# Attention stage of a fused block: new order of the stages in each engine's step, merged deviations, padded norm input, whole weight pieces, no idle-time matmuls

### What is the reference?

```python
x = x + window_attention(layernorm_over_channels(x))   # 8 images, 192 channels, 16x16; 8x8 windows, 12 heads
#   q, k, v projections; softmax(q k / 4 + rel_pos_bias) v; output projection and its bias
t = tokens(x)                                          # 2048 tokens of 192
t = t + switch_ffn(layernorm(t))                       # 9 experts 192 -> 768 -> 192, erf-gelu
#   every token goes through expert 0 ("common"); it is mixed with the routed expert's result
x = from_tokens(t)
```

### Which lines change?

- The lists of stages are put in a new order on PE, ACT, DVE and POOL. On DVE `add_bias` and `row_max` go from lag 2 to lag 3 and `add_bias` is the first stage of a step; `weights_to_keys_0`, `weightsT_0` and `attended_to_channels` take a lag that is one larger; `odd_scores` is now the last of PE's list.
- The two inverse deviations of a step are computed by one pair of POOL instructions on two columns, first in the step, instead of two pairs on one column each.
- `x2`, the input of both norms, is stored as three blocks of 64 with one unused element behind each, and is read and written as 3 x 64.
- The weight pieces are no longer handled two at a time with scale and cast back to back: `scale_w1`, `cast_w1`, `scale_w2`, `cast_w2`, `split_w1` and `split_w2` are stages of their own with lags. Each step still has one piece of W1 and one of W2.
- `keep_busy`, three matmuls a step whose result nobody reads, is gone.

```diff
-        x2 = sbw("x2", [128, NT, C], F32)
+        x2_room = sbw("x2", [128, NT, XB, C // XB + 1], F32)
+        x2 = x2_room[:, :, :, 0:C // XB]
...
-        PE_PROGRAM = (("x_to_tokens", 0), ("project_values", 1), ("weights_to_keys_1", 4),
-                      ("output_projection", 5), ("xh_to_channels", 7), ("project", 1), ("even_scores", 2),
-                      ("attend", 4), ("odd_scores", 2), ("logits", 7), ("normed_to_channels", 0),
-                      ("weights_to_keys_0", 3), ("keep_busy", 1), ("attended_to_channels", 4))
-        ACT_PROGRAM = (("keep_x", 0), ("keep_attendedT", 5), ("keep_values_0", 1), ("split", 0),
-                       ("keep_queries", 1), ("keep_xhT", 7), ("exponentials", 3), ("xh_high", 6), ("split", 0),
-                       ("keep_normedT", 0), ("weightsT_0", 3))
-        DVE_PROGRAM = (("statistics_1", 0), ("keep_values_1", 1), ("weightsT_1", 4),
-                       ("residual", 5), ("xh", 6), ("normed", 0), ("head_blocks", 1), ("add_bias", 2),
-                       ("normalise", 4), ("keep_logits", 7), ("row_max", 2))
-        POOL_PROGRAM = (("rstd_1", 0), ("softmax_shift", 3), ("split", 0), ("rstd_2", 5), ("xh_low", 6),
-                        ("split", 0))
+        XH_LAG = 6
+        PE_PROGRAM = (("weights_to_keys_0", 4), ("x_to_tokens", 0), ("attended_to_channels", 5),
+                      ("weights_to_keys_1", 4), ("project_values", 1), ("xh_to_channels", 7),
+                      ("output_projection", 5), ("project", 1), ("attend", 4), ("even_scores", 2),
+                      ("normed_to_channels", 0), ("logits", 7), ("odd_scores", 2))
+        ACT_PROGRAM = (("keep_x", 0), ("keep_attendedT", 5), ("scale_w2", 1), ("keep_values_0", 1), ("cast_w1", 1),
+                       ("weightsT_0", 4), ("keep_xhT", 7), ("cast_w2", 1), ("xh_high", XH_LAG), ("keep_queries", 1),
+                       ("exponentials", 3), ("keep_normedT", 0), ("scale_w1", 0))
+        DVE_PROGRAM = (("add_bias", 3), ("statistics_1", 0), ("row_max", 3), ("keep_values_1", 1), ("weightsT_1", 4),
+                       ("xh", XH_LAG), ("normed", 0), ("residual", 5), ("normalise", 4), ("keep_logits", 7),
+                       ("head_blocks", 1))
+        POOL_PROGRAM = (("softmax_shift", 3), ("split_w1", 2), ("xh_low", 6), ("split_w2", 1))
...
+            def deviations(step):
+
+                norms = slice(0 if step < NT else 1, 2 if step >= XH_LAG else 1)
+                r = rstd[:, step % 2, norms]
+                if step < NT:
+                    pool.wait_ge(mv1, step + 1)
...
+                if step >= XH_LAG:
+                    pool.wait_ge(mv2, step - XH_LAG + 1)
...
+                pool.tensor_tensor(r, mv[:, step % 2, norms, 1], eps[:, norms], ALU.add).then_inc(shifted, 1)
+                pool.wait_ge(shifted, step + 1)
+                pool.tensor_tensor(r, r, minus_half[:, norms], ALU.pow).then_inc(rstd_ready, 1)
...
-                stages(step, POOL_PROGRAM, (rstd_1, softmax_shift, rstd_2, xh_low), split_low)
+                if step < NT + XH_LAG:
+                    deviations(step)
+                stages(step, POOL_PROGRAM, (softmax_shift, xh_low, split_w1, split_w2))
...
-                dve.tensor_scalar(xn[:, :], x2[:, t, :], mv[:, 0, t % 2, 0:1], rstd[:, 0, t % 2:t % 2 + 1],
+                dve.tensor_scalar(blocks(xn[:, :]), x2[:, t], mv[:, t % 2, 0, 0:1], rstd[:, t % 2, 0:1],
...
-            def keep_busy(t):
-
-                if t >= 3:
-                    pe.wait_ge(pT_kept[1], t - 2)
-                for _ in range(3):
-                    pe.matmul(p_t[1][:, :], ident16[:, :],
-                              ones16[:, :].unsqueeze(1).to_broadcast([128, 4, 128]), start=True, stop=True)
```

More of the change, by code:

```diff
@@ L45 @@
 XW = HW + C + TAIL
+XB = 3
 ONE = HW + C
@@ L63, in packed_transposes, with blocks @@
     return mm
+def blocks(ap):
+    return ap.rearrange("p (b c) -> p b c", b=XB)
 def to_windows(ap):
@@ L169, in attention @@
     lane, token1, spare = g["lane"], g["token1"], g["spare"]
-    ohc = g["ohc"]
+    ohc, x2_room = g["ohc"], g["x2_room"]
     b2s, pid, w1stage, w2stage = (g[n] for n in ("b2s", "pid", "w1stage", "w2stage"))
@@ L217, in attention @@
         rstd = sb("rstd", [128, 2, 2], F32)
-        minus_half = sb("minus_half", [128, 1], F32)
+        eps = sb("eps", [128, 2], F32)
+        minus_half = sb("minus_half", [128, 2], F32)
         mx = sb("mx", [128, 2, NH], F32)
@@ L242, in attention @@
         idx = [xhl[:, :, :].rearrange("p t c -> p (t c)")[:, 0:2 * HL * L].bitcast(I32),
-            x2[:, :, :].rearrange("p t c -> p (t c)")[:, NT * C - HL * L:NT * C].bitcast(I32)]
+            x2_room[:, :, :, :].rearrange("p t b c -> p (t b c)")[:, NT * C - HL * L:NT * C].bitcast(I32)]
         room = xhT[:, :, :, :].rearrange("p t b n -> p (t b n)").bitcast(F32)
@@ L317, in attention @@
         mv1 = sem("mv1")
-        rstd1a = sem("rstd1a")
-        rstd1 = sem("rstd1")
+        shifted = sem("shifted")
+        rstd_ready = sem("rstd_ready")
         xn_ready = sem("xn_ready")
@@ L344, in attention @@
         mv2 = sem("mv2")
-        rstd2a = sem("rstd2a")
-        rstd2 = sem("rstd2")
         xh_ready = sem("xh_ready")
@@ L368, in attention @@
+        POOL_PROGRAM = (("softmax_shift", 3), ("split_w1", 2), ("xh_low", 6), ("split_w2", 1))
         STEPS = NT + 1 + max(lag for program in (PE_PROGRAM, ACT_PROGRAM, DVE_PROGRAM, POOL_PROGRAM)
                              for _, lag in program)
-        QUARTERS = 4 * (NE - 1)
-        FIRST_SPLIT = 2
-        STEPS = max(STEPS, FIRST_SPLIT + QUARTERS // 2)
+        HALVES = 2 * (NE - 1)
+        FIRST_SPLIT = 1
+        STEPS = max(STEPS, FIRST_SPLIT + HALVES + max(lag for _, lag in POOL_PROGRAM))
@@ L373, in attention @@
+        WEIGHT_STAGES = ("scale_w1", "cast_w1", "scale_w2", "cast_w2", "split_w1", "split_w2")
         BIAS_BANKS = (p_s[:, 0:512], p_s[:, 512:1024])
@@ L381, in score_cols, with stages @@
             return slice(place * GW, (place + 1) * GW)
-        def stages(step, program, functions, split):
+        def stages(step, program, functions):
             by_name = {f.__name__: f for f in functions}
-            quarter = 2 * (step - FIRST_SPLIT)
             for name, lag in program:
[L388 to L391, removed]
+                if name in WEIGHT_STAGES:
+                    half = step - FIRST_SPLIT - lag
+                    if 0 <= half < HALVES:
+                        by_name[name](half // 2, half % 2)
                 elif 0 <= step - lag < NT:
@@ L442, in sync_part @@
             image(1)
-            sp.wait_ge(consts0, 7)
+            sp.wait_ge(consts0, 9)
             sp.dma_start(w1s[LC:128, :, BIAS, :], zeros[LC:128, :].unsqueeze(1).to_broadcast([128 - LC, NE, FF])
@@ L521, in gpsimd_part @@
             pool.memset(minus_half[:, :], -0.5).then_inc(consts0, 1)
-            pool.wait_ge(consts0, 7)
+            pool.memset(eps[:, 0:1], 1e-6).then_inc(consts0, 1)
+            pool.memset(eps[:, 1:2], 1e-5).then_inc(consts0, 1)
+            pool.wait_ge(consts0, 9)
             for m in (ident, ident16):
@@ L534, in gpsimd_part @@
                                pattern=[[-HD, 2 * HG]], channel_multiplier=1).then_inc(consts0, 1)
-            pool.wait_ge(consts0, 12)
+            pool.wait_ge(consts0, 14)
             pool.affine_select(out=mask8[:, :], in_=mask8[:, :], compare_op=ALU.is_ge, fill=0.0, base=HD - 1,
                                pattern=[[HD, 2 * HG]], channel_multiplier=-1).then_inc(consts0, 1)
-            pool.wait_ge(consts0, 13)
+            pool.wait_ge(consts0, 15)
             pool.tensor_tensor(mask[:, :], mask8[:, 0:HG], mask8[:, HG:2 * HG], ALU.add).then_inc(consts0, 1)
-            pool.wait_ge(consts0, 14)
+            pool.wait_ge(consts0, 16)
             pool.tensor_tensor(parity[:, :], mask[:, 0:2], mask[:, 2:HG], ALU.add).then_inc(consts0, 1)
@@ L558, in gpsimd_part @@
                       allow_small_or_imprecise_dtypes=True).then_inc(consts0, 1)
-            pool.wait_ge(consts0, 23)
+            pool.wait_ge(consts0, 25)
             pool.memset(ones16[:, :], 1.0).then_inc(consts, 1)
@@ L566, in softmax_shift @@
                                    ALU.subtract).then_inc(s_sub, 1)
[L568 to L583, removed]
             def xh_low(t):
@@ L588, in xh_low, with split_w1 @@
                                    ).then_inc(xh_lo, 1)
[L590 to L595, removed]
+            def split_w1(e, tail):
+                if tail:
                     pool.wait_ge(tail_hi, e + 1)
-                    pool.wait_ge(s_sub, 2 * e + FIRST_SPLIT - 1)
+                    pool.wait_ge(s_sub, min(2 * e + FIRST_SPLIT + 1, NT))
                     mix = w1s[LC:128, e, MIX, :]
@@ L601, in split_low, with split_w2 @@
                 else:
[L602 to L605, removed]
+                    pool.wait_ge(w1_hi, e + 1)
```

(80 more changed lines are left out.)

### What did one profiled run look like?

The page is one execution under the profiler, slowest core; times in us unless marked ns, Lnnn a source line. Parts: engine busy times, 40 slices in busy tenths (PEclk is TensorE's granted clock), DMA queues, the critical chain, the costliest instruction groups (busy, mean ns, idle before and its releaser), DMA issues.

```text
span 314.6 us, 9766 instructions
## 1 busy us (share of the span) xinstructions
PE 276.9 (88%) x3725; PEld 244.8 (78%) x3725; DVE 236.5 (75%) x511; ACT 189.7 (60%) x417; POOL 166.3 (53%) x204
## 2 busy tenths in 40 slices
PE   0099749989999999999898899998999999999994
PEld 0095527777777777777688789998999999999992
DVE  1433387898989898988834779978899998987473
ACT  0544736778788888877764455546646455454544
POOL 5101359788888888887821100027777777543200
PEclk9999959999999999999857999999999999999999
DMA  7997227452525270504350020003756667621266
GB/s 254 231 246 178 56 82 251 170 140 77 140 76 140 78 188 3 141 3 127 93 186 2 0 82 2 2 19 85 172 140 155 140 161 149 150 66 35 67 188 175
DMA packets 37008, 36.56 MB, mean 116 GB/s; under 512 B 14151, under 2 KB 32906, under 8 KB 36707
## 3 DMA queue, kind: packets, MB, share of 16 engines
q1 hardware_dynamic: 34099, 27.00, 32.6%
q0 software_dynamic: 2576, 6.85, 8.7%
q10 hardware_dynamic: 288, 2.10, 1.7%
HBM read 21.72 MB, written 10.09 MB: 101 GB/s over the span
## 4 chain that ended last, share of the span: by engine, by line
PE 71%; DVE 10%; issue 7%; DMA 5%; ACT 5%; POOL 1%; SPq 1%; DVEq 0%; POOLq 0%; ACTq 0%
PE p_s L1605 11%; PE p_t L1605 10%; PE p_v L1634 9%; PE p_qk L1634 8%; PE p_qk L974 7%; PE p_v L989 4%; PE p_x L1066 4%; PE p_s L1000 3%; PE p_t L1024 3%; PE p_v L1049 3%; DVE sc L844 3%; PE p_n L1058 2%; DMA xhl<-n_L_conv_rel_coords_dram 2%; DVE on L870 2%; PE p_n L62 1%
## 5 line engine op out<-in xcount | busy, mean ns | idle before, releaser
L1504 DVE TENSOR_TENSOR hp<-hf,hp 128x384 f16<-128x384 f32 x78 | 42.8, 558 | 23.0 <-ACT hf L1301 22.2
L1242 POOL DMA_INDIRECT token_outputs<-yo,target x23 | 32.5, 1411 | 21.7 <-DVE yo L1519 21.1
L1236 POOL DMA_INDIRECT rows<-token_rows,source x23 | 24.5, 1065 | 34.0 <-DVE source L1458 27.3
L571 POOL TENSOR_SCALAR rstd<-mv 128x1 f32<-128x1 f32 x32 | 7.1, 223 | 55.8 <-DVE mv L813 40.5
L1298 ACT ACTIVATE hp<-p_t 128x384 f16<-128x384 f32 x38 | 18.6, 490 | 27.9 <-PE p_t L1605 26.4
L1298 ACT ACTIVATE hp<-p_s 128x384 f16<-128x384 f32 x40 | 19.6, 490 | 25.7 <-PE p_s L1605 25.7
L974 PE MATMUL p_qk<-xnT,wT 96*128 96x128 f32 x192 | 26.2, 289 | 0.0
L974 PEld LDWEIGHTS p_qk<-xnT,wT 96*128 96x128 f32 x192 | 24.0, 200 | 0.5 <-issue 0.2
L565 POOL TENSOR_TENSOR sc<-sc,mx 128x768 f32<-128x768 f32 x16 | 23.5, 1470 | 0.0
L1491 DVE COPY w1d<-w1s 128x3072 f16 x23 | 22.2, 966 | 1.5 <-issue 1.2
L604 POOL TENSOR_TENSOR w2s<-w2s 128x576 f16<-128x576 f32 x16 | 20.4, 1277 | 5.2 <-ACT w2s L738 4.6
(11 more groups left out here) (217 smaller groups left out, 748.0 us busy)
## 6 DMA issues: line engine op xcount, KB each, us to landing
w2s<-in_L_ffn_W_dram SPq DMA_DIRECT2D x8, 576.0 KB, 4.9
w1stage<-in_L_ffn_W_dram SPq DMA_DIRECT2D x18, 192.0 KB, 5.2
w1s<-in_L_ffn_W_dram SPq DMA_DIRECT2D x8, 384.0 KB, 3.6
sorted_rows<-rows SPq DMA_DIRECT2D x18, 128.0 KB, 2.1
xin<-in_x_dram SPq DMA_DIRECT2D x8, 192.0 KB, 3.5
token_outputs<-xhT POOLq DMA_DIRECT2D x1, 1536.0 KB, 10.6
token_rows<-xhl SPq DMA_DIRECT2D x1, 1536.0 KB, 8.6
xhl<-token_outputs SPq DMA_DIRECT2D x8, 192.0 KB, 4.2
```

The costliest lines, as they stand in the source:

```text
L1236: pool.indirect_dma_start(out=rows[:, j % RB, :], out_offset=None, in_=xt, in_offset=bass.IndirectOffsetOnAxis(ap=source[:, j:j + 1], axis ...
L1242: pool.indirect_dma_start(out=ys, out_offset=bass.IndirectOffsetOnAxis(ap=target[:, j:j + 1], axis=0), in_=yo[:, j % YB, :], in_offset=Non ...
L1504: dve.tensor_tensor(hp[:, n % 2, 1, HF * h:HF * h + HF, :], hf[:, n % 2, h, :].rearrange("p (f t) -> p f t", f=HF), hp[:, n % 2, 0, HF * h ...
```

### How fast was the old version?

| what | value |
|---|---|
| median time | 313.02 us |
| the profiled execution: its time, span | 316.37 us, 314.6 us |
| busy over the span: PE, DVE, ACT, POOL | 88%, 75%, 60%, 53% |
| score bias add on DVE (L844), mean of one | 957 ns |
| softmax shift on POOL (L565), mean of one | 1470 ns |
| exponentials on ACT (L685), mean of one | 843 ns |

### What was expected?

The prediction took PE to bound the attention step, with DVE next. The step would fall from 7.99 to about 7.0 us; 13.5 steps times 1.0 us gave 13.5 us, hence 299.5 us, range 292 to 308.

### Did it help?

Run time went down by 3.1%.

The kernel after takes 303.27 us (median, 303.05 to 303.36), the kernel before 313.42 us in the same comparison. The ratio is 0.9692, 95% interval 0.9652 to 0.9731: faster by 3.1%. Ratios here leave out executions that took over 1.5% longer than the fastest of the same kernel, as one of the kernel before did (321.35 us). The profiled executions took 316.37 us before and 303.05 us after.

A forecast was written before the change was run, and what follows sets the result against it.

The forecast's parts named there:

- 13.5 steps of 1.0 us: Steady attention stretch of about 108 us: each step 1.0 us shorter, 13.5 us in all.
- That PE bounds the old step, and the filler is part of what fills it: Steady attention steps: PE busy 96%, 7.7 us of a 7.99 us step, of which the filler takes 0.87 us.
- That without the filler PE has about 6.8 us of work, and the step falls to about 7.0: Steady attention steps: from 7.99 to about 7.0 us, PE's 6.8 us and a little waiting; longest serial chain 5 to 6 us.
- That the two norm instructions come near 360 ns, which gives back up to 1.07 us of DVE time a step: DVE's two norms in each step: from 1109 and 684 ns to near 360 when read as 3 x 64.
- That the start and the expert part stay as they are: Outside the steady steps: no change in the start, bound by loading the bias, or in the expert part after attention.
- The way to the other side that it named: Attention steps: PE gaps halve the clock, 3 us or more per step; five eat the gain, about 316 us; slower chance 0.05.

### Why was the prediction right in its direction and size, and wrong about where the gain came from?

The prediction was 299.5 us, 292 to 308; the kernel took 303.27, a gain of 10.15 us where 13.5 were forecast. The main cause of the gain is the new order of the stages together with the padded norm input: VectorE (DVE) no longer makes TensorE (PE) wait in each step, so that PE works without a gap, and ten warm steps, those at the full clock, fell from 79.22 to 68.26 us. The filler is the three matmuls a step whose result nobody reads. A warm step took 7.99 us before, 7.84 with the padding alone, 7.43 with the whole change but the filler kept, and 6.83 with the whole change. Taking out the filler gained 0.60 us a step only under the new order, and it cost about 7 us in the start.

That the total came so near is in part luck. The forecast was 13.5 steps of 1.0 us and nothing elsewhere. In the profiled executions ten steps gave 10.96 us, the four steps before them, in which the pipeline fills, lost 4.29, and the end of the attention part and the expert part, where no gain was forecast, gave 6.14, some of it by the clock.

- **That PE bounds the old step, and the filler is part of what fills it.** Wrong. PE was busy 96% of a stretch, but the filler lay in a wait. With the filler alone taken out of the old order, warm steps stayed at 7.7 to 8.2 us, PE's wait for the normalised heads grew from 0.25 or 0.53 to 0.90 or 1.18 us, and the kernel became slower, ratio 1.030 (1.017 to 1.043). The step was set by a ring of waits: from the odd scores on PE through the bias add and the normalised heads on DVE back to PE, and in every second step by way of the key blocks on DVE behind a stalled norm.
- **That without the filler PE has about 6.8 us of work, and the step falls to about 7.0.** Right in size: 6.83 us, and the chain of a warm step is PE alone. But this holds for the new order, which lets the bias add and the heads finish while PE has other work. With the filler put back into the new order the step was 7.43 us.
- **That the two norm instructions come near 360 ns, which gives back up to 1.07 us of DVE time a step.** Right in kind. They came to 464 ns, 0.87 us less together. The reason is the stall beside GpSimd: contiguous, the norm takes 366 to about 380 ns when it starts with no GpSimd instruction running, and up to 1706 ns when it starts beside one; padded, it takes about 465 ns either way. In the old order that moved the step by 0.15 us only, ratio of the time 0.9933 (0.9885 to 0.9981); in the new order without the padding the steps were 7.64 us in the mean and the kernel took 309.45 us (306.88 to 317.23; the lowest two, 306.88 and 307.38, had a mean clock of 0.955). The section "Who interferes with whom" of the page "SBUF — State Buffer" of the Trainium skill says that a VectorE instruction of this kind, when it uses both ports, and a GpSimd instruction lock each other out for a whole instruction. The trace of the new order without the padding agrees: a norm of 1.70 us began 0.08 us after a GpSimd subtraction of 1.67 us and ended 0.11 us after it.
- **That the start and the expert part stay as they are.** This is the step that failed by most: the start lost 4.3 us in the profiled executions, and would have gained without the loss of the clock. PE waits for the position bias at about 35 to 38 us, and there its granted clock falls from 1.00 to 0.50 (2.4 to 1.2 GHz). In the kernel before, with filler in each step, it was back at about 48 us, and the stretch from the bias add of tile 0 to that of tile 4 took 31.12 us; in the kernel after it was back at about 67 us, and the stretch took 35.41 us. With the filler put back for the first five tiles alone the stretch took 27.04 us, the clock from 45 to 65 us was 0.99 instead of 0.50, and the kernel took 296.30 us (295.52 to 301.12).
- **The way to the other side that it named**, gaps of PE without the filler and half the clock in several steps, is what happened in the old order without the filler (mean granted clock 0.888 to 0.936, against 0.946 to 0.989 with it). In the kernel after the clock fell too, in about three steps of the filling pipeline: the intervals between bias adds from tile 1 to tile 4 were 10.24, 11.95 and 8.23 us, against 7.78, 7.14 and 7.13 with the filler put back for the first five tiles. There it began at one wait, that for the bias, and not at gaps in the steps: from 85 to 125 us PE is busy without a gap, at a clock of 1.00. The prediction priced this way as a loss of the whole gain, and left it out of the forecast itself.
- What was not isolated: the merged deviations and the separate weight stages were not undone alone, so their part in the 6.83 us step is open. The clock of 0.61 from 155 to 170 us in the kernel before, at the end of its attention part, and of 1.00 in the kernel after was seen in the profiles and not tested by a run.

### What carries over to other kernels?

A busy engine is the bound only if nothing it does lies inside a wait: follow the chain of waits round one period and see which instructions are on it, before taking an instruction's time as gain. Matmuls that nobody reads can be free and useful in one order and cost their full time in the next; where an engine must idle once, keep them around that place alone (here 296.30 us with the filler in the first five steps, against 303.27 with none and 305.69 with all). And a relief of an engine is worth little until the order makes that engine the next bound: the padding of the norm input gave 0.15 us a step in the old order and 0.8 us in the new one.

### What did the runs show of the hardware that was not expected?

In the kernel after PE counted as busy without a gap, 20.00 of 20 us from 45 to 65 us, and its granted clock stayed at 0.50 all that time; it came back at about 67 us. In the kernel before it came back within some 3 us of the first filler after the wait for the bias, as the timeline of PE shows (the transposes at 48.84 take 0.55 us, those at 45.19 take 0.90):

```profile
45.19 0.90 PE L1024 MATMUL p_t<-ident,sc 128*128 128x128 f32 x3
45.88 1.49 PE L1039 MATMUL p_t<-ones,ident 128*128 128x512 f16 x3
...
48.84 0.55 PE L1024 MATMUL p_t<-ident,sc 128*128 128x128 f32 x3
```

The section "What's actually happening" of the page "TensorE: Matmul & The Clock Gate" of the Trainium skill says that the clock has two levels and is set by how busy PE has been. The two levels are in these traces; 20 us that the profile counts as fully busy did not bring the higher one back. The low stretch that began at the wait for the bias ended at about 45, 48, 48 and 57 us in the four profiles with filler there, and at about 60, 62 and 67 us in the three without. The 45 and the 57 us are of the new order with the same first fillers, so the end also varies for a reason that these runs do not show.
